# A four-layer convolution kernel: overlapped chunks in the linear attention, and two of four bilinear corners weighed on ScalarE in the last stage

### Which function is being tuned?

```python
# layer 0: 4 heads of 32, chunks of 1024 positions
qs = softmax(qc, axis=-1)            # over the positions of a chunk
ks = softmax(kc, axis=-2)            # over the 32 channels of a head
ctx = einsum('gkdi,gkdj->gkij', ks, vc)
out = einsum('gkdi,gkij->gkdj', qs, ctx)
y = W_out @ out + b_out              # then a group norm

# layer 3: per position and kernel tap (9 taps), four corners
val = g00*(1-wy1)*(1-wx1) + g01*(1-wy1)*wx1 + g10*wy1*(1-wx1) + g11*wy1*wx1
val = val * mask
out = einsum('bckhw,ock->bohw', val, weight) + bias
```

### What was edited?

Two parts. In layer 0 the staged input `xs` and the keys `ek` get two buffers each, the loops over chunks are unrolled, the keys of chunk c + 1 are made and reduced while chunk c goes through its small products, the output y passes in two halves of 512 through bank 4 of PSUM, the small products move to bank 7, and the statistics of a chunk are taken during the next. In the final stage (`not prepare`) VectorE multiplies only corners 0 and 1 of each tap by their weights; ScalarE multiplies corners 2 and 3, one instruction of 64 elements per tap and corner (18 a step), with the weight as its scale from a copy made once a group; VectorE waits for them before it adds the corners. ScalarE copies the transposed tile of step s - 1 after it has weighed step s.

```diff
-        xs = T[:, 0:CHUNK]
-        ek = T[:, CHUNK:3 * CHUNK]
+        xs = [T[:, i * CHUNK:(i + 1) * CHUNK] for i in range(2)]
+        ek = [T[:, (2 + 2 * i) * CHUNK:(4 + 2 * i) * CHUNK] for i in range(2)]
...
-                        ch.own(ch.after().tensor_tensor(Gs, Gs, w.unsqueeze(2).to_broadcast([128, 4 * KK, C]), ALU.mult))
+                        if prepare:
+                            ch.own(ch.after().tensor_tensor(Gs, Gs, w.unsqueeze(2).to_broadcast([128, 4 * KK, C]), ALU.mult))
+                        else:
+                            upper = G[:, b].rearrange("p k (q c) -> p k q c", c=C)[:, :, 0:2, :]
+                            w2 = w.rearrange("p (k q) -> p k q", q=4)[:, :, 0:2].unsqueeze(3).to_broadcast([128, KK, 2, C])
+                            ch.own(ch.after().tensor_tensor(upper, upper, w2, ALU.mult))
+                            v.wait_ge(lower_weighed, g * STEPS + (s + 1))
...
+                def chunk(c):
+
+                    slot, more = c % 2, c + 1 < NCHUNK
 
                     for i in range(2):
                         v.wait_ge(q_mm, c * 2 + (i + 1))
                         ch.named(ch.after().tensor_reduce(nmq[:, i:i + 1], ps[:, 2 * i:2 * i + 2, :].rearrange("p b n -> p (b n)"),
                                                           AX.X, ALU.max, negate=True), q_max, c * 2 + (i + 1))
...
+                    if more:
+                        stage(c + 1)
+                    steps_of(c, slot, (0,), False)
+                    if c > 0:
+                        statistics(c - 1)
+                        steps_of(c - 1, 1 - slot, (None,))
+                    for i in range(2):
+                        normalize_keys(c, i)
+                    steps_of(c, slot, (1,), False)
...
+                    if more:
+                        keys(c + 1, 0)
                     v.wait_ge(t1_mm, c + 1)
-                    ch.named(ch.after().tensor_copy(t1_sb[:].rearrange("p i c -> p (i c)"), ps[:, 4, 256:384]), t1_cp, c + 1)
+                    ch.named(ch.after().tensor_copy(t1_sb[:].rearrange("p i c -> p (i c)"), ps[:, 7, 256:384]), t1_cp, c + 1)
+                    steps_of(c, slot, (2,), False)
+                    if more:
+                        keys(c + 1, 1)
...
+                    def weigh_lower(g, s):
+                        b = s % NG
+                        act.wait_ge(gathered[b], g * (KK * 16 * STEPS // NG) + KK * 16 * (s // NG + 1))
+                        if s == 0:
+                            weights = metas[:].rearrange("p e m -> p (e m)")[:, bass.ds(g % 2 * META + STEPS * KK, WTS)]
+                            ch.after()
+                            ch.own(nc.scalar.copy(wact[:, :], weights))
+                            ch.after()
+                        for k in range(KK):
+                            for q in range(2, 4):
+                                corner = G[:, b, k, C * q:C * q + C]
+                                n = (s * KK + k) * 4 + q
+                                ins = nc.scalar.activation(corner, corner, ACT.Identity, bias=zero[:, 0:1], scale=wact[:, n:n + 1])
+                        ins.then_inc(lower_weighed, 1)
+
                     with act.Fori(0, GROUPS) as g:
-                        steps_of(g, range(STEPS))
+                        for s in range(STEPS):
+                            weigh_lower(g, s)
+                            if s > 0:
+                                turned(g, s - 1)
+                        turned(g, STEPS - 1)
+                        ch.restart()
                     return
...
-                with pe.Fori(0, NCHUNK) as c:
+
+                def key_matmuls(c):
                     pe.wait_ge(staged, c + 1)
...
+                    if c + 1 < NCHUNK:
+                        key_matmuls(c + 1)
+                    steps_of(c, (1,), False)
...
                     pe.wait_ge(at_cp, c + 1)
                     for h in range(2):
-                        mm = pe.matmul(ps[:, 2 + h, :], at_bd[:, :], xs[:, 512 * h:512 * h + 512], start=True, stop=True)
-                    mm.then_inc(y_mm, 1)
+                        pe.wait_ge(y_cp, 2 * c + (h + 1))
+                        pe.matmul(ps[:, 4, :], at_bd[:, :], xs[c % 2][:, 512 * h:512 * h + 512], start=True, stop=True).then_inc(y_mm, 1)
+                    if c + 1 < NCHUNK:
+                        query_matmuls(c + 1)
```

More of the change, by code:

```diff
@@ L34 @@
 META = 4 * (KK + 4 * KK)
+WTS = STEPS * 4 * KK
 TAB_W = HW + 3
@@ L184, in build @@
         V = sb("sampled", [128, 2, KK * C])
+        wact = sb("weights_of_group", [128, WTS])
         W = sb("weighted_corners", [128, 4, KK * C])
@@ L218, in build @@
         gather_may_start = sem("gather_may_start")
+        lower_weighed = sem("lower_weighed")
         weighted, transposed, vt_copied, proj_done, group_added, res_loaded, out_stored = map(sem, (
@@ L225, in build @@
         pad1_2 = R2[:, :].rearrange("p (h w) -> p h w", w=PAD1)
-        xs = T[:, 0:CHUNK]
-        ek = T[:, CHUNK:3 * CHUNK]
-        eq = T[:, 3 * CHUNK:5 * CHUNK]
-        eqT = T[:, 5 * CHUNK:7 * CHUNK]
+        xs = [T[:, i * CHUNK:(i + 1) * CHUNK] for i in range(2)]
+        ek = [T[:, (2 + 2 * i) * CHUNK:(4 + 2 * i) * CHUNK] for i in range(2)]
+        eq = T[:, 6 * CHUNK:8 * CHUNK]
+        eqT = T[:, 8 * CHUNK:10 * CHUNK]
         u_, v_ = T[:, 0:DN], T[:, DN:2 * DN]
@@ L732, in _ @@
                 group_norm(0, 18, EPS)
-                ek4 = ek.rearrange("p (i t d) -> p i t d", i=2, d=32)
+                ek4 = [a.rearrange("p (i t d) -> p i t d", i=2, d=32) for a in ek]
                 kmax, ksum = (kst[:, q, :].rearrange("p (i t) -> p i t", i=2) for q in range(2))
@@ L737, in stage, with keys, normalize_keys, statistics @@
                 def stage(c):
-                    ch.named(ch.after().tensor_scalar(xs, R1[:, bass.ds(c * CHUNK, CHUNK)], scale, shift, ALU.mult, ALU.add),
+                    if c >= 2:
+                        v.wait_ge(y_mm, 2 * (c - 1))
+                    ch.named(ch.after().tensor_scalar(xs[c % 2], R1[:, c * CHUNK:(c + 1) * CHUNK], scale, shift, ALU.mult, ALU.add),
                               staged, c + 1)
-                def chunk(c, last):
-                    slot = c % 2
-                    steps_of(c, slot, (0,), False)
-                    for i in range(2):
[L748 to L752, removed]
+                def keys(c, i):
+                    v.wait_ge(k_mm, c * 2 + (i + 1))
+                    kps = ps[:, 2 * i:2 * i + 2, :].rearrange("p b n -> p (b n)").rearrange("p (t d) -> p t d", d=32)
+                    ch.own(ch.after().tensor_reduce(kmax[:, i], kps, AX.X, ALU.max))
+                    ch.named(ch.after().tensor_tensor(ek4[c % 2][:, i], kps, wide(kmax[:, i]), ALU.subtract), k_sub, c * 2 + (i + 1))
+                def normalize_keys(c, i):
+                    v.wait_ge(k_exp, c * 2 + (i + 1))
+                    ch.own(ch.after().tensor_reduce(ksum[:, i], ek4[c % 2][:, i], AX.X, ALU.add))
+                    ch.own(ch.after().reciprocal(kmax[:, i], ksum[:, i]))
+                    ch.named(ch.after().tensor_tensor(ek4[c % 2][:, i], ek4[c % 2][:, i], wide(kmax[:, i]), ALU.mult), k_norm, c * 2 + (i + 1))
+                def statistics(c):
+                    v.wait_ge(y_cp, 2 * c + 3)
+                    for i in range(2):
+                        ch.own(ch.after().bn_stats(bst[:, 2 * c + i, :], R2[:, c * CHUNK + 512 * i:c * CHUNK + 512 * i + 512]))
+                def chunk(c):
+                    slot, more = c % 2, c + 1 < NCHUNK
                     for i in range(2):
@@ L768, in chunk @@
                     for i in range(2):
-                        ch.named(ch.after().scalar_tensor_tensor(out=m_bd[:, i, :], in0=ps[:, 4, 128 * i:128 * i + 128],
+                        ch.named(ch.after().scalar_tensor_tensor(out=m_bd[:, i, :], in0=ps[:, 7, 256 + 128 * i:384 + 128 * i],
                                                                  scalar=sumq[:, 2 + i:3 + i], in1=head_mask[:, :], op0=ALU.mult, op1=ALU.mult),
                                   m_cp, c * 2 + (i + 1))
+                    if more:
+                        keys(c + 1, 0)
                     v.wait_ge(t1_mm, c + 1)
-                    ch.named(ch.after().tensor_copy(t1_sb[:].rearrange("p i c -> p (i c)"), ps[:, 4, 256:384]), t1_cp, c + 1)
+                    ch.named(ch.after().tensor_copy(t1_sb[:].rearrange("p i c -> p (i c)"), ps[:, 7, 256:384]), t1_cp, c + 1)
+                    steps_of(c, slot, (2,), False)
+                    if more:
+                        keys(c + 1, 1)
                     v.wait_ge(at_mm, c + 1)
@@ L776, in chunk @@
                         q = slice(64 * i, 64 * i + 64)
-                        ins = ch.after().tensor_copy(at_bd[q, q], ps[q, 4, 384:448])
+                        ins = ch.after().tensor_copy(at_bd[q, q], ps[q, 7, 384:448])
                         if i == 0:
@@ L782, in chunk @@
                     steps_of(c, slot, (3,), False)
```

(63 more changed lines are left out.)

### Where does the old version spend its time?

One profiled execution on the slowest core, in us unless ns is written; L12 is line 12 of the kernel. 1 busy time (PEld: TensorE's weight loads), 2 busy tenths in 40 slices (PEclk: granted clock), 3 DMA queues, 4 the chain that ended last, 5 costly groups with the idle time before them and its releaser, 6 DMA issues. The chain is left out here.

```text
span 9975.5 us, 87165 instructions
## 1 busy us (share of the span) xinstructions
PE 5363.0 (54%) x26226; PEld 3359.3 (34%) x26226; DVE 6519.8 (65%) x7085; ACT 2086.7 (21%) x3544; POOL 6318.5 (63%) x5206
## 2 busy tenths in 40 slices
PE   4545665567755546577755646578755622221221
PEld 3322224345532224355532233356522311111111
DVE  5699647689975656689965666699955543333333
ACT  1323232223312312232212312222302200000000
POOL 0000007767777657677777657677777667777777
PEclk7777787788877777788877877788877855555555
DMA  2000033322233533322233433322233433333333
GB/s 69 19 0 0 20 107 95 97 89 78 78 104 96 147 110 97 103 80 78 78 107 94 147 111 97 102 77 76 78 112 121 124 97 97 97 97 96 98 97 89
DMA packets 443197, 887.47 MB, mean 89 GB/s; under 512 B 119073, under 2 KB 268919, under 8 KB 439925
## 3 DMA queue, kind: packets, MB, share of 16 engines
q0 software_dynamic: 248832, 679.81, 23.4%
q1 hardware_dynamic: 190708, 129.65, 4.4%
q10 hardware_dynamic: 3456, 75.50, 1.8%
HBM read 763.04 MB, written 121.53 MB: 89 GB/s over the span
## 5 line engine op out<-in xcount | busy, mean ns | idle before, releaser
L633 POOL DMA_INDIRECT gathered_corners<-gather_table,metas x5184 | 6310.2, 1217 | 3632.3 <-issue 2928.1
L692 DVE TENSOR_TENSOR gathered_corners<-gathered_corners,metas 128x2304 f32<-128x2304 f32 x432 | 1105.1, 2558 | 1813.8 <-DMA gathered_corners<-gather_table,metas 1761.7
L1270 PE MATMUL ps<-ident,sampled 128*128 128x128 f32 (+1 forms) x2160 | 492.4, 383 | 2704.6 <-DVE sampled L697 2676.6
L1270 PEld LDWEIGHTS ps<-ident,sampled 128*128 128x128 f32 (+1 forms) x2160 | 327.8, 184 | 2922.9 <-issue 2503.2
L1073 ACT COPY sampled_by_channel<-ps 128x512 f32<-128x512 f32 x576 | 336.7, 585 | 4594.6 <-PE ps L1270 3581.7
L1341 PE MATMUL ps<-region,woff 128*128 (+1 forms) x3456 | 1183.1, 499 | 23.6 <-ACT region L1058 23.6
L1267 PE MATMUL ps<-ident,weighted_corners 128*128 128x128 f32 (+1 forms) x5760 | 854.4, 317 | 250.0 <-DVE weighted_corners L690 247.9
L1267 PEld LDWEIGHTS ps<-ident,weighted_corners 128*128 128x128 f32 (+1 forms) x5760 | 809.6, 219 | 335.3 <-issue 207.3
L861 DVE TENSOR_TENSOR work<-work 128x768 f32<-128x768 f32 x960 | 888.5, 953 | 17.8 <-ACT work L1136 11.1
L1341 PEld LDWEIGHTS ps<-region,woff 128*128 128x128 f32 x3456 | 655.3, 193 | 499.8 <-issue 50.2
L1254 PE MATMUL ps<-sampled_by_channel,w 128*64 128x256 f32 x2880 | 700.2, 469 | 0.0
(11 more groups left out here) (205 smaller groups left out, 6814.8 us busy)
## 6 DMA issues: line engine op xcount, KB each, us to landing
gathered_corners<-gather_table,metas POOLq DMA_INDIRECT x5184
x_after_layer<-region ACTq DMA_DIRECT2D x8, 4608.0 KB, 12.7
gather_table<-tabst SPq DMA_DIRECT2D x192, 192.0 KB
region<-in_x_dram ACTq DMA_DIRECT2D x12, 1536.0 KB, 10.4
region<-x_after_layer ACTq DMA_DIRECT2D x4, 4608.0 KB, 16.0
res<-x_after_layer SPq DMA_DIRECT2D x144, 128.0 KB
out_dram<-ob SPq DMA_DIRECT2D x144, 128.0 KB
indices_and_weights<-region SPq DMA_DIRECT2D x16, 810.0 KB, 4.9
```

The costliest lines, as they stand in the source:

```text
L633: pool.indirect_dma_start(out=G[:, s % NG, k, :], out_offset=None, in_=table, in_offset=bass.IndirectOffsetOnAxis(ap=idx[:, s * KK + k:s * ...
L692: ch.own(ch.after().tensor_tensor(Gs, Gs, w.unsqueeze(2).to_broadcast([128, 4 * KK, C]), ALU.mult))
L1270: mm = pe.transpose(out_m, V[:, s % 2, 128 * m:min(128 * m + 128, KK * C)], ident[:, :])
```

### How long did it take before?

| | |
|---|---|
| Median time | 9973.77 us |
| Profiled execution | 9977.16 us, span 9975.5 us |
| Busy: TensorE / VectorE / ScalarE / GpSimd | 5363.0 / 6519.8 / 2086.7 / 6318.5 us |
| Gathers, L633 | 5184, 1217 ns mean |
| Corner multiply, L692 | 432 of 128x2304, 2558 ns mean |
| Sum of corner pairs, L694 and L697 | 1358 and 758 ns mean |

### What happened to the run time?

The kernel needs nearly the same time, 0.13% more.

The kernel after takes 9987.82 us (median of 32 runs), the kernel before 9973.91 us (32 runs): a ratio of 1.0013, 95% interval 1.0008 to 1.0019. The change makes the kernel slower by 0.13%, some 14 us. The forecast was 10,115 us, with a range of 9,940 to 10,190. The profiled execution spans 9988.1 us, against 9975.5 us before.

A forecast was written before the change was run, and what follows sets the result against it. The prediction took a loop over the final stage's two corner buffers as the bound. It summed 9974 + 145 (slower steps) + 15 (weight copy and restarts) - 20 (layer 0) to about 10,115 us, range 9,940 to 10,190.

The forecast's parts named there:

- 160 us lost in the final stage: Final stage: about 1.0 us more in each of 144 steps, about 145 us, plus some 15 us once-a-group costs.
- 20 gained in layer 0: Layer 0, first pass: overlap removes VectorE waits, 1 to 4 us a chunk, about 20 us in all.
- the slower side: Whole kernel: the change makes it slower, chance 0.76; faster had 0.18, within 0.2% had 0.06.
- a loop over the two corner buffers: Final stage: a step's sampled tile must end before the next step but one is gathered; 13.1 us a step becomes 14.1.
- land in 8.2 us: Final stage: corners land and VectorE starts 8.2 us after the gather taken as the step's last.
- ScalarE's price: Final stage: about 0.33 us per 64-element ScalarE instruction, 6.0 for 18; landing to sampled about 8.4 us, not 4.8.
- The 15 us set down for the copy of weights: Final stage: some 15 us in all for copying weights and restarting once a group.
- this stretching: Final stage: a gather waiting behind the 2.56 us multiply is stretched about 1.7 us; 0.4 in the two-step sum after.
- nothing: Layer 0, passes other than the first: VectorE waits for gathers there too, so nothing is gained.

### Why was the prediction wrong?

The forecast was 10,115 us: 160 us lost in the final stage, 20 gained in layer 0. The kernel measured 9987.82 us, since the final stage gained about 78 us and layer 0 lost about 89. Both signs were wrong, and the two errors cancelled in part: that the total lies inside the stated range of 9,940 to 10,190, and on the slower side as forecast, is luck. With the final stage's half of the change alone the kernel took 9895.6 us, with layer 0's half alone 10063.08, against 9973.83 for the kernel before.

**Step that failed first: what paces the final stage.** The forecast took it that a loop over the two corner buffers sets the step (gather, land in 8.2 us, weigh, release). It took the gather that starts at 9003.45 us for the last of the step that is weighed at 9012.75. Counted from the first gather of the stage, that one is the fourth of its step; the ninth starts at 9009.85, 2.9 us before the weighing. The start of the stage, where the steps can be counted from the first gather, shows the error; a timeline of the kernel before:

```profile
8071.78 0.94 POOL L633 DMA_INDIRECT gathered_corners<-gather_table,metas  x1 [42.10 <-DMA metas<-indices_and_weights]
...
8081.75 0.94 POOL L633 DMA_INDIRECT gathered_corners<-gather_table,metas  x1 [0.30 <-issue]
8083.00 0.94 POOL L633 DMA_INDIRECT gathered_corners<-gather_table,metas  x1 [0.30 <-issue]
...
8084.66 2.56 DVE L692 TENSOR_TENSOR gathered_corners<-gathered_corners,metas 128x2304 f32<-128x2304 f32 x1 [33.12 <-DMA gathered_corners<-gather_table,metas]
8085.49 2.54 POOL L633 DMA_INDIRECT gathered_corners<-gather_table,metas  x1 [0.30 <-issue]
8087.25 1.36 DVE L694 TENSOR_TENSOR gathered_corners<-gathered_corners 128x1152 f32<-128x1152 f32 x1
8088.34 1.09 POOL L633 DMA_INDIRECT gathered_corners<-gather_table,metas  x1 [0.30 <-issue]
8088.72 0.76 DVE L697 TENSOR_TENSOR sampled<-gathered_corners 128x576 f32<-128x576 f32 x1
```

The ninth gather starts at 8081.75 us and the weighing at 8084.66: landing takes 2.9 us from the start of the gather, not 8.2 from its end. The next step's nine gathers start at 8083.00 and are four along when the first step's sampled tile ends at 8089.48; the weighing frees the buffer 6.5 us before the third step's first gather (8095.98) needs it. The same holds for every step: at least 5.3 us lie between the two before the change, and at least 1.5 after it. So GpSimd never waits: the stage is paced by its own nine gathers, at 1.25 us each, or 11.25, and by what stretches them. The releaser "DVE sampled L697" in the rows is an inference from a semaphore event nearby; a gap of 0.30 us, the same as all others, says that nothing was waited for. The test: with the final stage's half of the change alone and the weighing made 1.2 us later in each of 144 steps, the kernel took 9909.36 us, 14 more than without, where a buffer loop would have asked for about 84.

**Right in size, but off the path: ScalarE's price.** The forecast of 0.33 us for a small ScalarE instruction with scale and bias in tiles, 6.0 us for 18, came out at 6.07. It lengthens the time from landing to the sampled tile from 4.8 to 8.3 us, and that is paid once, at the very end: 3.4 us. The 15 us set down for the copy of weights and the restart of each group were not paid either: the idle time between the stage's gathers is 394.5 us in both kernels.

**What pays instead: gathers that meet VectorE.** A gather that starts during one of VectorE's two instructions on corners, the multiply and the first sum, ends 0.82 us (median of each kind) after that instruction; all others take their 0.95 us. At 8085.49 one starts inside the 2.56 us multiply, which ends at 8087.22, and takes 2.54 us, 1.6 more than usual. With the halved multiply the same gather takes 1.38 us; another now meets the sum and takes 1.85 us. Over all steps that is 0.5 us a step less, 13.06 to 12.52 us, 79 us over the stage; the stretching summed over the stage's 1,296 gathers falls from 261 to 182 us, which is the whole gain. Leaving the upper corners unweighted altogether gave 11.54 us a step and a kernel of 9756.53 us, 139 less than with their multiply, while ScalarE's 6.07 us stayed and the stretching fell from 178 to 40 us. That the stretching is VectorE's doing is shown by these runs; how the two collide is not. The Trainium skill, GPSIMD Engine Reference, Specifications, says that GpSimd's SBUF interfaces are shared with VectorE, with contention for instructions that have two SBUF inputs; the multiply and the sums here are of that kind, and by that rule the traces agree. In the second to the ninth chunk of layer 0 in the three sampled passes of the kernel before, the 48 gathers that start during VectorE's multiply of the keys (two tiles of SBUF) are stretched as well, by 15.9 us in all, and the 48 that start during its subtraction of the key maxima (one input from PSUM) are not (less than 0.1 us in all).

The forecast did count this stretching, but as 1.7 us (0.4 after the change) inside a loop of two steps where the slower weighing outweighed it, and for the multiply alone; it was instead all that the change could move, and the sum stretches gathers too.

**Layer 0, pass 0: fewer waits were expected, a new wait came.** The forecast had 1 to 4 us a chunk, 20 us in all, of gain; the pass lost 27.5 us by the end of its layer 0. In the new order VectorE makes all of the next chunk's keys before it copies the small matrix that the output product needs. In the first chunk TensorE stands 2.83 us, its granted clock is then 0.50 (1.2 GHz) where it was 1.00 (2.4 GHz) from 136 to 140 us, at the next keys' products, and output and queries, which stand in line, take longer, the output product 2.08 us in place of 1.13: VectorE waits 8.44 us for the queries. The stand of 2.83 us comes back in the first eight of the nine chunks, and in each the clock is 0.50 by the second half of the output product. With only that copy put ahead of the second half of the keys the gap is 0.58 us, the clock over the output products is 1.00 in all nine chunks, the wait in the first is 2.25 us and the kernel takes 9950.95 us, 37 less. Pass 0's layer 0 then ends 41.4 us earlier, 13.9 us before the old kernel's; a chunk takes 22.7 to 25.7 us, where it took 28.4 to 30.6, and 26.1 to 27.0 before the change. So the order made pass 0 slower; the halving of the output and the single bank were still there when it got faster than before the change, and what they cost by themselves was not measured. With the order mended the overlap gives 13.9 us of the 20 that were forecast. How much of the 41 us is the gap and how much the clock was not separated: the copy's move shortens both. Worked out from the mean clock and its two levels, TensorE is at half clock for about 29 of the 180 us from 140 to 320 us before the change, 79 after it and 32 with the copy moved. The Trainium skill, TensorE: Matmul & The Clock Gate, Part 1, says that the clock is granted at full or half rate by how busy TensorE has lately been; the rows show both levels, and in these chunks a stretch of standing ahead of the lower one, but a stand is not needed for it: in the kernel before TensorE also stands only 0.58 us there, and in seven of nine chunks the clock falls to 0.50 while the output product runs. In the second chunk it takes 3.62 us, where in the first it took 1.99:

```profile
162.13 3.62 PE L1330 MATMUL ps<-work,at_bd 128*128 128x512 f32 x4 [0.58 <-DVE at_bd L777]
```

**Layer 0, passes 1 to 3: "nothing" was 58 us.** It is true that gathers pace these chunks. But they stop when both corner buffers are full, and the new prologue puts staging, two halves of keys, query maxima and another staging ahead of the first weighing: 14.1 us after the staging, where it was 1.4. The first group of each pass took 12.0, 15.0 and 18.1 us longer, 45 in all. With the first weighing moved back ahead of the keys the kernel took 9967.02 us, 21 less; that recovers 22.3 of the 45, and the rest stays, since the second weighing still stands behind them: the gathers of the third step start 31 to 33 us after the first gather of the pass, where it was 29 to 32 before the change and 44 to 50 after it, but those of the fourth 51 to 53 us, where it was 42 to 45 before. In groups 1 to 8, of the second to the ninth chunk, the gathers run 1.0 us a group slower (23 us over three passes; the sum of their durations grows from about 41.6 to 42.6 us). It is stretching again: as many gathers as before, 48, start during the multiply of the keys, but nearer to its start, and are stretched by 35.0 us in all, not 15.9. Together that is 68 us, 10 more than the 58; the rest of the passes is 10 us shorter (5137.5 us in place of 5147.3), which is no more than traces with the same code there differ by (5138.7 to 5147.3).

**The main cause of the measured outcome**, then: the gain of 78 us (gathers stretched less by VectorE) is a little less than the loss of 89 us, about 30 from pass 0's order on VectorE, which leaves TensorE standing and then at half clock, and about 58 from the sampled passes, mostly from gathers halted at their entry.

### What carries over to other kernels?

Count the steps of a loop from its first instruction before you say what releases what: here a releaser in a row whose gap was as short as all others had released nothing. On a stage paced by GpSimd's gathers, the length of VectorE's instructions on SBUF matters and not the time that the weighing takes, so work moved to ScalarE paid here although ScalarE took 6.07 us for what VectorE does in about 1.2. When chunks are overlapped, put the small copy that TensorE waits for ahead of the next chunk's bulk work, and in the prologue serve the step that frees the gather's buffers first.

### What did the runs show of the hardware that was not expected?

A gather issued while a VectorE multiply of 2.56 us ran took 2.54 us in place of 0.95, ending about 0.8 us after the multiply; behind the instructions of 1.36 us it is the same 0.8 us. The earlier in the instruction the gather starts, the more it is stretched, so a step's stretching depends on phase as much as on VectorE's work: leaving out a 1.36 us multiply shortened a step by 0.95 us, of which only 0.4 was its own. Gathers that start during VectorE's reductions, statistics and copies, or during its subtraction with one input from PSUM, were not stretched (less than 0.1 us in all for each kind, over the second to the ninth chunk of three passes). ScalarE instructions of 64 elements with scale and bias in tiles follow each other at 0.34 us (6.07 / 18), each shown as 0.43 us long. TensorE's granted clock was 0.50 within 2.3 us of the end of each of eight stands of 2.83 us, in the first of them right at its end. After stands of 0.58 us it was 1.00 over the same product in twelve chunks of three kernels, and in seven chunks of the kernel before it fell to 0.50 while the product ran, so the stand alone does not decide it.
